# Attention and experts in one program: the pause moved to step 20, expert steps between attention's parts, projections at the end of odd steps

**Trace summary.** The page is one execution under the profiler, slowest core; times in us unless marked ns, Lnnn a source line. Parts: engine busy times, 40 slices in busy tenths (PEclk is TensorE's granted clock), DMA queues, the critical chain, the costliest instruction groups (busy, mean ns, idle before and its releaser), DMA issues.

```text
span 363.1 us, 10240 instructions
## 1 busy us (share of the span) xinstructions
PE 308.6 (85%) x3808; PEld 255.2 (70%) x3808; DVE 276.1 (76%) x587; ACT 202.4 (56%) x616; POOL 177.0 (49%) x169
## 2 busy tenths in 40 slices
PE   0882479889888885999999999999999899999970
PEld 0872146556556554999999999999999666665650
DVE  6867978999999997667759677686686388888860
ACT  3832124454445443676767767767677766666430
POOL 3510007777777772166666656666566538003020
PEclk9996566999999998799999999999999999999995
DMA  8999971111111114022222222222210099102010
GB/s 230 243 222 149 334 177 47 54 53 53 46 54 54 53 54 127 23 58 64 62 78 67 61 74 61 62 67 69 68 45 31 25 248 283 54 2 60 2 47 15
DMA packets 47489, 32.48 MB, mean 89 GB/s; under 512 B 3738, under 2 KB 44221, under 8 KB 47440
## 3 DMA queue, kind: packets, MB, share of 16 engines
q1 hardware_dynamic: 43120, 23.36, 27.9%
q0 software_dynamic: 4320, 8.47, 6.7%
HBM read 16.47 MB, written 15.80 MB: 89 GB/s over the span
## 4 chain that ended last, share of the span: by engine, by line
PE 51%; DVE 18%; POOL 17%; issue 8%; DMA 2%; SPq 1%; POOLq 0%; DVEq 0%
PE t_ps L524 18%; PE y_ps L533 18%; POOL slot_rows L347 17%; DVE sb_mx L862 5%; PE s_ps L441 5%; DVE sb_probs L866 5%; PE m_ps L516 2%; PE qk_ps L430 2%; PE v_ps L461 2%; PE y_ps L404 1%; DMA sb_gbias<-in_L_ffn_gate_b 1%; DVE sb_stats L635 1%; PE t_ps L398 1%; DVE sb_xnT L645 1%; DMA slot_rows<-sb_xn,sb_pos 1%
## 5 line engine op out<-in xcount | busy, mean ns | idle before, releaser
L368 POOL DMA_INDIRECT token_results<-sb_ys,sb_xs x71 | 85.3, 1202 | 65.0 <-ACT sb_ys L615 51.8
L608 ACT ACTIVATE sb_hT<-t_ps,sb_wl 128x128 f32<-128x128 f32 x284 | 81.0, 368 | 43.8 <-PE t_ps L524 42.5
L347 POOL DMA_INDIRECT slot_rows<-sb_xn,sb_pos x64 | 63.2, 987 | 55.4 <-DVE sb_late L798 35.2
L524 PE MATMUL t_ps<-sb_xsT,sb_wl 128*128 128x128 f32 x568 | 76.8, 279 | 0.0
L533 PE MATMUL y_ps<-sb_wl,sb_hT 128*128 128x128 f32 x568 | 76.0, 277 | 0.5 <-DVE sb_ys L915 0.5
L524 PEld LDWEIGHTS t_ps<-sb_xsT,sb_wl 128*128 128x128 f32 x568 | 70.7, 196 | 0.4
L533 PEld LDWEIGHTS y_ps<-sb_wl,sb_hT 128*128 128x128 f32 x568 | 70.0, 194 | 0.6 <-ACT sb_hT L608 0.6
L893 DVE COPY sb_wl<-sb_expert_weights 128x1156 f32 x71 | 54.5, 767 | 20.3 <-issue 20.3
L588 ACT COPY sb_vbd<-v_ps 64x64 f32<-64x64 f32 x128 | 26.4, 206 | 50.7 <-PE v_ps L461 48.8
L441 PE MATMUL s_ps<-sb_km,sb_rot 32*64 32x256 f32 x352 | 32.0, 434 | 19.3 <-DVE sb_probs L866 13.3
L862 DVE TENSOR_REDUCE sb_mx<-s_ps 128x16 f32<-128x1024 f32 x32 | 39.0, 1220 | 10.8 <-PE s_ps L441 10.8
(11 more groups left out here) (99 smaller groups left out, 377.6 us busy)
## 6 DMA issues: line engine op xcount, KB each, us to landing
slot_rows<-sb_zeros SPq DMA_DIRECT2D x1, 4680.0 KB, 28.9
sb_xs<-slot_rows SPq DMA_DIRECT2D x36, 130.0 KB, 2.3
sb_expert_weights<-in_L_ffn_w SPq DMA_DIRECT2D x1, 2048.0 KB, 33.1
sb_expert_weights<-in_L_ffn_w SPq DMA_DIRECT2D x8, 256.0 KB, 6.3
sb_xn<-token_results SPq DMA_DIRECT2D x3, 512.0 KB, 6.7
sb_expert_weights<-token_results SPq DMA_DIRECT2D x3, 512.0 KB, 8.4
out<-sb_acc SPq DMA_DIRECT2D x3, 512.0 KB, 4.3
sb_acc<-in_L_attn_x SPq DMA_DIRECT2D x3, 384.0 KB, 5.6
```

The lines of the kernel that those rows point to most:

```text
L347: pool.indirect_dma_start(xg_dram, bass.IndirectOffsetOnAxis(ap=pos[:, k, t:t + 1], axis=0), xn[:, t, :], None).then_inc(scattered[h], 16)
L368: pool.indirect_dma_start(y_dram, bass.IndirectOffsetOnAxis(ap=xs[:, u, ICOL:ROW].bitcast(I32), axis=0), ys[:, w, :], None, bounds_check=T ...
L524: mm = pe.matmul(t_ps[:, FC * (m % 2) + f, :], wl[:, m % RING, f * P:(f + 1) * P], xsT[:, m % 2, :], start=True, stop=True)
L608: ins = act.activation(hT[:, m % 2, f, :], t_ps[:, FC * (m % 2) + f, :], ACT.Gelu, bias=wl[:, m % RING, W_B1 + f:W_B1 + f + 1])
```

**Old kernel.**

| | us |
|---|---|
| median of 3 runs | 365.13 (364.6 to 365.6) |
| the profiled execution's own time | 364.86 |
| its span | 363.1 |
| PE busy | 308.6 (85%) |
| DVE busy | 276.1 (76%) |
| ACT busy | 202.4 (56%) |
| POOL busy | 177.0 (49%) |

**Reference program.**

```python
xn = layernorm(x)                                   # x: (2, 2048, 128) f32
q, k, v = split(xn @ w_attn.T)                      # 16 heads of 8, chunks of 64
q, k = rope(q), rope(k)
p = softmax(q @ k.T / sqrt(8))                      # within each chunk of 64
attn = (p @ v) @ w_proj.T
topv, topi = top_k(xn @ gate_w + gate_b, 2)         # 8 experts, 2 per token
ffn = sum over the 2 chosen e of softmax(topv)_e * (gelu(xn @ w1[e] + b1[e]) @ w2[e] + b2[e])
out = x + attn + ffn                                # all in f32
```

**Modification.** The pause stands behind step 20 in place of 18. Expert step 0 runs behind part 2 of step 20, expert steps 1 to 71 behind its part 3, and the last two behind part 0 of step 21. The projection of a pair, which stood in part 0 of the even step, behind the first scores, stands at the end of the odd step before. The product for v moves from part 1 to the head of part 0. The transposed slot rows go through another PSUM tile (v_ps in place of m_ps), the waits between experts and attention are set to suit, and ScalarE computes one Gelu ahead of the experts and one Exp behind its last expert work. `LATE_PAIR`, the first pair whose rope runs beside the experts, goes from 11 to 12 with the pause.

```diff
@@ -169,6 +169,7 @@
         xsT = sb("xsT", [P, 2, P])
         wl = sb("wl", [P, RING, W_ALL])
         hT = sb("hT", [P, 2, FC, P])
+        warm = sb("warm", [1, 2])
         ys = sb("ys", [P, RING, P])
 
         got = [xn[:, :, 0:C], wall[:, :, :].rearrange("p e w -> p (e w)")[:, 0:TILES * C].rearrange("p (t c) -> p t c", c=C)]
@@ -233,10 +234,9 @@
             for n in range(-2, TILES + LAG):
                 for part in range(4):
                     attention(n, part, lambda s: 0 <= n - s < TILES)
+                    for k in expert_steps(n, part):
+                        experts(k, lambda s: 0 <= k - s < SLOT_TILES)
                 between(n)
-                if n == EXPERTS_BEHIND:
-                    for k in range(SLOT_TILES + EXPERTS_LAG):
-                        experts(k, lambda s: 0 <= k - s < SLOT_TILES)
 
         def wait_from(eng, semaphore, value):
 
@@ -446,19 +446,21 @@
                 if n == -2 and part == 0:
                     pe.wait_ge(wT_copied, WT_COPIES)
                 if part == 0:
+                    if n == -2:
+                        project(0)
+                    if has(2):
+
+                        wait_from(pe, vbd_ready, n - 2)
+                        if n == EXPERTS_BEHIND + 1:
+
+                            pe.wait_ge(xsT_ready, SLOT_TILES)
+                        pe.matmul(v_ps[:, 0, :], xnT[:, (n - 2) * P:(n - 1) * P], wv[:, :], start=True, stop=True).then_inc(v_done, 1)
                     if has(1):
 
                         pe.wait_ge(km_ready, 2 * ((n - 1) // 2) + 2)
                         wait_from(pe, sub_done, n - 1)
                         scores(n - 1, (0, 2)).then_inc(s_half, 1)
-                    if n % 2 == 0 and (n + 2) // 2 < LATE_PAIR:
-
-                        project((n + 2) // 2)
                 if part == 1:
-                    if has(2):
-
-                        wait_from(pe, vbd_ready, n - 2)
-                        pe.matmul(v_ps[:, 0, :], xnT[:, (n - 2) * P:(n - 1) * P], wv[:, :], start=True, stop=True).then_inc(v_done, 1)
                     if has(1):
 
                         pe.wait_ge(s_half, n)
@@ -467,6 +469,9 @@
 
                     pe.wait_ge(sub_done, n - 1)
                     wait_from(pe, pT_ready, n - 2)
+                    if n == EXPERTS_BEHIND + 1:
+
+                        pe.wait_ge(hT_ready, SLOT_TILES)
                     for s in range(8):
                         mm = pe.transpose(t_ps[:, s, :], pr[:, n % 2, 2 * s:2 * s + 2, :].rearrange("p h k -> p (h k)"), ident)
                     mm.then_inc(t_done, 1)
@@ -477,6 +482,9 @@
                         pe.wait_ge(pT_ready, n - 2)
                         pe.wait_ge(vbd_ready, n - 2)
                         wait_from(pe, yT_ready, n - 3)
+                        if n == EXPERTS_BEHIND + 1:
+
+                            pe.wait_ge(biased, SLOT_TILES)
                         vbd_a = vbd[:, a, :, :].rearrange("p q w -> p (q w)")
                         for c in range(2):
                             cs = slice(CHUNK * c, CHUNK * (c + 1))
@@ -497,11 +505,14 @@
                         pe.wait_ge(yT_ready, n - 3)
                         wait_from(pe, acc_done, n - 4)
                         pe.matmul(m_ps[:, 0, :], yT[:, n % 2, :], wp[:, :], start=True, stop=True).then_inc(o_done, 1)
+                    if n % 2 == 1 and (n + 3) // 2 < LATE_PAIR:
+
+                        project((n + 3) // 2)
 
             def experts(n, has):
                 if n == 0:
 
-                    pe.wait_ge(acc_done, EXPERTS_BEHIND - 3)
+                    pe.wait_ge(vbd_ready, EXPERTS_BEHIND - 1)
                 if n == 1:
 
                     pe.wait_ge(pT_ready, EXPERTS_BEHIND - 1)
@@ -513,7 +524,7 @@
                     q = n // 2
                     pe.wait_ge(xs_in[q % (XS_RING // 2)], 16 * (q // (XS_RING // 2) + 1))
                     wait_from(pe, xsT_ready, n)
-                    pe.transpose(m_ps[:, 0, :], xs[:, n % XS_RING, 0:C], ident).then_inc(xsT_done, 1)
+                    pe.transpose(v_ps[:, 1, :], xs[:, n % XS_RING, 0:C], ident).then_inc(xsT_done, 1)
                 if has(1):
 
                     m = n - 1
@@ -536,12 +547,6 @@
                 pair, stage = rope_step(n)
                 if stage == 0 and LATE_PAIR <= pair < TILES // 2:
                     project(pair)
-                if n == SLOT_TILES + EXPERTS_LAG - 1:
-
-                    pe.wait_ge(xsT_ready, SLOT_TILES)
-                    pe.wait_ge(hT_ready, SLOT_TILES)
-                    pe.wait_ge(biased, SLOT_TILES)
-
             everything(attention, experts, route_counts)
 
 
@@ -599,6 +604,10 @@
                     mask_keys(pair, (0, 1))
 
             def experts(n, has):
+                if n == 0:
+                    act.activation(warm[:, 0:1], kc[0:1, K_ID:K_ID + 1], ACT.Gelu)
+                if n == SLOT_TILES + 1:
+                    act.activation(warm[:, 1:2], kc[0:1, K_ID:K_ID + 1], ACT.Exp)
                 if has(1):
 
                     m = n - 1
@@ -904,7 +913,7 @@
 
                     dve.wait_ge(xsT_done, n + 1)
                     wait_from(dve, h_done, n - 1)
-                    dve.tensor_copy(xsT[:, n % 2, :], m_ps[:, 0, :]).then_inc(xsT_ready, 1)
+                    dve.tensor_copy(xsT[:, n % 2, :], v_ps[:, 1, :]).then_inc(xsT_ready, 1)
                 if has(-1):
                     copy_weights(n + 1)
                 if has(2):
@@ -934,11 +943,22 @@
 ROUTE_END = ROUTE_WEIGHTS + 3
 WT_COPIES = 5
 LAG, EXPERTS_LAG = 4, 3
-EXPERTS_BEHIND = 18
+EXPERTS_BEHIND = 20
 
 
 LATE_PAIR = (EXPERTS_BEHIND + 2) // 2 + 1
 ROPE_EVERY = 12
+
+
+def expert_steps(n, part):
+
+    if (n, part) == (EXPERTS_BEHIND, 2):
+        return range(1)
+    if (n, part) == (EXPERTS_BEHIND, 3):
+        return range(1, SLOT_TILES + 1)
+    if (n, part) == (EXPERTS_BEHIND + 1, 0):
+        return range(SLOT_TILES + 1, SLOT_TILES + EXPERTS_LAG)
+    return range(0)
 
 
 def rope_step(k):
```

**Effect.** Faster: a run takes 4.4% less time than it did.

The kernel after takes 348.99 us (median of 4 runs, 348.17 to 349.21) against 364.89 for the kernel before: a ratio of 0.9557, 95% interval 0.9535 to 0.9579. The forecast was 352.5 us with a range of 348.5 to 356.5; 15.9 us were saved where 12.6 were forecast. The span of the profiled execution goes from 363.1 to 347.3 us.

The account below looks back on a forecast made before the run. Three stages before the tail: attention beside GpSimd's scatter, which gates the experts, the TensorE-bound expert loop, then VectorE-bound attention. 365.1 − 8.7 (two steps) − 1.7 (scatter) − 1.5 (drain) − 0.7 (late projection) = 352.5 us, range 348.5 to 356.5.

Parts of the forecast that it names:

- The scatter sets when the experts begin, and it comes 1.7 us earlier: Before the experts: GpSimd's scatter, not attention, gates them; step 2's 1.70 us projection wait goes, taking 1.7 us off.
- A pair of steps shortens from 10.62 to 9.92 us and two more steps fit: Attention beside the scatter: earlier projection removes VectorE's 0.70 us wait per even step, 5.6 us over steps 4 to 18.
- Step 20 ends 1.6 us after the rows land: Start of the experts: step 20's subtract begins at 140.9 and ends at 142.1 us, the rows land at 140.5.
- an early Gelu table: Start of the experts: the Gelu table is loaded early, part of what was taken to cancel the 1.6 us lateness.
- the two counterweights: Start of the experts: attention pieces keeping TensorE at work and the early Gelu table, taken to cancel the 1.6 us.
- Two steps of 4.37 us leave the end: Attention behind the experts: two steps move ahead of them, 8.7 us less at the end.
- The end of the expert loop, the drain, gives 1.5 us: Last expert product to next maximum, 285.71 to 287.98 us: scores already computed in the drain save 1.5 us.
- a late projection out of the loop 0.7: TensorE-bound expert loop: one late projection leaves it, under 1 us, taken as 0.7 us.
- The late steps were taken to be bound by VectorE: Attention steps behind the experts: bound by VectorE, one costing 4.37 us.
- The strongest way to a slower kernel: Beside the scatter: pairs keep 10.62 us, step 20's subtract ends 7.9 us behind the rows; about 367 us; slower 0.03.

**Why the prediction was right, and which step was too small.**

The kernel got 15.9 us faster (348.99 against 364.89); 12.6 us were forecast. The gains that the sum named came to 12.97 us in the traces. The measured time lies just above the lower end of the range because one gain of 2.8 us was left out, and the range was just wide enough for it.

The main cause of the outcome is that two attention steps moved from behind the experts, where each cost 4.37 us, into the time in which GpSimd scatters the rows, and that they fit there only because the projection of q and k is issued a step earlier. Neither half does it alone. With the pause moved in the kernel before and nothing else, the time was 365.16 against 365.22 us. With all of the change but the place of the pause it was 357.84, and TensorE stood idle 10.34 us before the rows landed. With all of it but the early projections it was 358.43, and the experts began 8.22 us later.

- *The scatter sets when the experts begin, and it comes 1.7 us earlier because step 2's routing no longer waits for a projection.* Right: the first scatter moved from 54.64 to 52.88 us, and the first rows were taken up 1.61 us earlier. With the projections put back the scatter began at 54.88. In the kernel after, though, the chain into the experts runs through VectorE's step 20, not the scatter.
- *A pair of steps shortens from 10.62 to 9.92 us and two more steps fit.* Right, a little better: 9.82 us, and step 20's subtract (the scores less their maximum) began at 140.56 us where 140.9 was forecast. With the projections put back a pair took 10.62 us again.
- *Step 20 ends 1.6 us after the rows land; the attention work between the first expert steps, which keeps TensorE busy, and an early Gelu table make up for it.* Right as a net, and in part by luck, as one of the two counterweights was worth nothing. The subtract ended 1.04 us after the rows were taken up, and the second expert product (the second one with an expert's second weight, from which the loop keeps its pace) came 2.05 us earlier, 1.61 of it from the rows. The Gelu table gave nothing: in the kernel before it was loaded at 138.68 us, 1.96 us sooner than in the kernel after, and ahead of the first Gelu, at 145.48, ScalarE had waited 5.51 us for TensorE. The work on TensorE made up for the late step. From the first rows to the second product it was 7.56 us in the kernel before, at a mean granted clock of 0.56, and 7.12 in the kernel after, at 1.00. With all expert steps in one block it was 10.47 and the start cost 2.58 us, because TensorE waited 3.81 us for VectorE and then ran at a granted clock of 0.60 from 146 to 150 us.
- *Two steps of 4.37 us leave the end.* Right: 8.74 us.
- *The end of the expert loop, the drain, gives 1.5 us, and a late projection out of the loop 0.7.* Right in kind and near in size: 1.32 and 0.86. Of the drain's gain about half (0.67 us) went when the expert steps stood in one block again. The other 0.65 us are near the 0.54 us for which TensorE, in the kernel before, stood idle between the last product and the next scores, where it had to wait for VectorE's last expert bias; the change sets that wait further on, but no run took it alone.
- *The late steps were taken to be bound by VectorE, at 4.37 us each, and the new place of the product for v got no term.* This is the step that failed. VectorE's reduce (the maximum) waited 0.68 us in each late step of the kernel before for the scores, and TensorE, between them, waited 0.23 us for the subtract with nothing to do. With v at the head of the step TensorE fills that wait, and the second half of the scores follows the first at once: 4.10 us a step. From the first maximum to the last that is 48.03 us with v put back against 45.32 us, 2.7 us over 11 steps. The kernel with v put back took 351.61 us; by the ratios to the kernel before, 0.9653 against 0.9557, that is 1.0% more. Work that stands behind a wait in TensorE's order cannot run in it. The Trainium skill's "TensorE: Matmul & The Clock Gate", section "The mechanism", says that its matmuls start and end in strict program order. The trace agrees: with v put back, the product at 291.16 us ran between the two halves of the scores as written, though its place in PSUM had been free since 288.2.

The strongest way to a slower kernel, that the projection only displaces VectorE's wait and a pair keeps 10.62 us, did not come about. The run with only the pause moved met its condition, with a pair of 10.62 us, and took 365.16 us where about 367 was named: the two steps' gain was eaten as said, and the 0.05 us more in each expert step did not show, as the loop kept its 1.90 us.

The Exp table at the other end was not tested by itself. The load of a table took 1.28 us both before and after; "ScalarE: Activation LUTs" of the Trainium skill, section "What ACT_TABLE_LOAD costs", has about 1.28 us for it, and the trace agrees.

**What to carry to other kernels.**

Moving work into the shadow of a long transfer pays only up to what the shadow can hold: add up the engine that bounds the stage in the shadow, and shorten that first, or the move is worth nothing (moving the pause alone gave a ratio of 0.9992 here). In a stage that looks bound by one engine, look whether that engine waits in each step for a second one which itself waits with independent work still queued behind the wait: moving 0.4 us of such work, the product for v, ahead of the wait gave 0.27 us in every step (4.37 to 4.10). Where two stages meet, put the first operations of the next stage between the last parts of the present one on every engine, so that TensorE does not pay for the wait twice, once in time and once in clock.

**What the runs showed of the hardware that was not expected.**

The granted clock added to what a wait cost where two stages meet. With all expert steps in one block TensorE waited 3.81 us at their start, and in the 4 us from 146 to 150 us, at a granted clock of 0.60, the trace has 25 matmul instructions where the kernel after, at 1.00, has 39. A longer wait did less harm where small products ran between the landing of the rows and the first expert. With the pause back behind step 18 TensorE was idle for 10.34 us, and the attention products of step 18 took the slow stretch (1.08 us for 32 products that take 0.65 us at full clock). From the first rows to the second expert product it was then 7.61 us, against 7.12 in the kernel after and 10.47 with one block.
